# Layer norms normalised on GpSimd from an SBUF copy, with new constants for the order of the work

## The diff under test

VectorE now copies the centred values from their bank to SBUF as soon as the square is done ("aside"); that copy, no longer the product, frees the bank. GpSimd forms the product from SBUF. The copy lies in the place that the modulation writes afterwards. Besides, the scheduler's constants are other ones: the leads and lengths of the attentions, the block order in a few places, the share LIVELY for warm matmuls (0.45 to 0.72), how many filled bank pairs may queue for ScalarE and VectorE (9 and 9 to 2 and 3), AHEAD, and SOONER. L1c no longer takes its maxima in halves, and the first maxima pass of a pair waits only for the low parts of that pair.

```diff
--- before.py
+++ after.py
@@ -122,12 +122,13 @@
         self.of = self.j = self.first = None
 
 
-FIRST_SOONER = [0.0]
-LEAD = {"L0s": 31.0, "L0c": 9.0, "L1s": 15.5, "L1c": 13.5, "L2s": 28.5, "L2c": 9.0, "L3s": 20.0, "L3c": 11.5}
-LENGTH = {"L0s": 31.0, "L0c": 9.5, "L1s": 8.5, "L1c": 6.5, "L2s": 29.0, "L2c": 6.5, "L3s": 12.0, "L3c": 6.5}
-HALF_MAXIMA = ("L1c", "L1s", "L3c", "L3s")
+FIRST_SOONER = [0.0, -2.0]
+LOW_ON_POOL = 0
+LEAD = {"L0s": 31.0, "L0c": 12.5, "L1s": 13.5, "L1c": 18.0, "L2s": 28.5, "L2c": 9.5, "L3s": 18.5, "L3c": 11.0}
+LENGTH = {"L0s": 35.5, "L0c": 11.5, "L1s": 10.0, "L1c": 5.5, "L2s": 33.5, "L2c": 6.5, "L3s": 14.0, "L3c": 6.5}
+HALF_MAXIMA = ("L1s", "L3c", "L3s")
 HALF_SCORES = ()
-FF_LENGTH = [10.0, 17.0, 17.0, 12.0]
+FF_LENGTH = [9.0, 15.5, 17.5, 11.0]
 
 
 class Plan:
@@ -159,8 +160,8 @@
         return k
 
 
-WOVEN = ("c00 c01 c10 c11 c20 c21 c30 c31 n00 n01 n10 n11 n20 n21 n30 n31 k00 k01 k10 k11 k20 k21 k30 k31",
-         "c00 c01 c10 c11 c20 c21 c30 c31 n00 n01 n10 n11 n20 n21 n30 n31 k00 k01 k10 k11 k20 k21 k30 k31")
+WOVEN = ("c00 c01 c10 c11 c20 c21 c30 c31 n00 n01 n10 n11 n20 n21 n30 n31 k00 k01 k10 k11 k20 k30 k21 k31",
+         "c00 c10 c01 c11 c20 c21 c30 c31 n00 n01 n10 n11 n20 n21 n30 n31 k00 k01 k10 k11 k20 k21 k30 k31")
 
 
 def block_order():
@@ -193,18 +194,19 @@
     slot = pl.turn("ln", len(pl.ln_free))
     centre = pl.add("centre", "pe", key, 858, [src, pl.ln_free[slot]], banks=1, s=s)
     square = pl.add("square", "act", key, 494, [centre, pl.ln_free[slot]], s=s)
+    hold = pl.hqk_free[s % 2] if head else []
+    aside = pl.add("aside", "dve", key + 0.01, 602, [square, *hold], s=s)
     var = pl.add("var", "pe", key + 0.02, 858, [square], banks=1, s=s)
     log = pl.add("ln_log", "act", key + 0.04, 590, [var], s=s)
     rstd = pl.add("ln_exp", "act", key + 0.06, 536, [log], s=s)
-    normed = pl.add("normed", "dve", key + 0.08, 610, [rstd, centre], s=s)
+    normed = pl.add("normed", "pool", key + 0.08, 1264, [rstd, aside], s=s)
     made = None if head else pl.mod_set[0 if ln in ((0, 0), (0, 1)) else 2]
-    hold = pl.hqk_free[s % 2] if head else []
     h = pl.add("modulate", "act", key + 0.1, 1430 if head else 712, [normed, made, *hold], s=s)
-    log.frees, normed.frees = [var], [centre]
-    for st in (centre, square, var, log, rstd, normed, h):
+    log.frees, aside.frees = [var], [centre]
+    for st in (centre, square, aside, var, log, rstd, normed, h):
         st.slot, st.ln, st.head, st.src = slot, ln, head, src
         st.centre, st.square, st.var, st.log, st.rstd, st.normed = centre, square, var, log, rstd, normed
-        st.hold = hold
+        st.hold, st.aside = hold, aside
     square.hold, h.set_by = pl.ln_free[slot], made
     pl.ln_free[slot] = h
     if head:
@@ -238,8 +240,8 @@
         swap = pl.add("swap", "dve", key + 0.015, 110 + n * 1.04, [rot], G=G, a=a, s=s)
         add = pl.add("rope_add", "pool", key + 0.02, 60 + n * 2.3, [swap], G=G, a=a, s=s)
         hi = pl.add("hi", "act", key + 0.03, 70 + n * 0.95, [add, *hold], G=G, a=a, s=s)
-        if a.turned and cross_k is None:
-            lo = pl.add("lo_q", "pool", key + 0.04, 60 + n * 2.3, [hi, add], G=G, a=a, s=s)
+        if cross_k is None and (a.turned or G.n < LOW_ON_POOL):
+            lo = pl.add("lo_q", "pool", key + 0.04, 1115, [hi, add], G=G, a=a, s=s)
         else:
             lo = pl.add("lo", "dve", key + 0.04, 70 + n * 1.15, [hi, add], G=G, a=a, s=s)
         rot.frees = [fill] if p else []
@@ -576,9 +578,10 @@
     for k, (p, t) in enumerate(turns):
         key = tm + 0.85 * span * k / len(turns)
         for j in ((0, 1) if a.name in HALF_MAXIMA else (None,)):
-            fill = pl.add("max", "pe", key, mm, [*G.low, old2 and old2.parts], mode=mode, banks=2 if j is None else 1,
+            low = [x for x in G.low if x.p in (None, p)]
+            fill = pl.add("max", "pe", key, mm, [*low, old2 and old2.parts], mode=mode, banks=2 if j is None else 1,
                           G=G, p=p, t=t)
-            red = pl.add("reduce", "dve", key + 0.01, rd if j is None else 0.5 * rd + 37, [fill, old2 and old2.parts],
+            red = pl.add("reduce", "dve", key + 0.01, rd if j is None else 0.5 * rd + 30, [fill, old2 and old2.parts],
                          G=G, p=p, t=t)
             red.frees = [fill]
             fill.fill = red.fill = fill
@@ -676,12 +679,12 @@
 
     a, red = G.a, G.maxima[-1]
     red.frees = []
-    less = pl.add("less", "dve", key + 0.02, 740, [red], G=G, p=p)
+    less = pl.add("less", "dve", key + 0.02, 706, [red], G=G, p=p)
     less.frees, less.fill, less.red = [red.fill], red.fill, red
     ex = pl.add("exp", "act", key + 0.03, 580, [less], G=G, p=p, t=0)
     total = pl.add("total", "dve", key + 0.04, 707, [ex, pl.scale_last.get((G.par, p))], G=G, p=p)
     inverse = pl.add("inverse", "dve", key + 0.05, 110, [total], G=G, p=p)
-    scale = pl.add("scale", "pool", key + 0.06, 1450, [inverse], G=G, p=p)
+    scale = pl.add("scale", "pool", key + 0.06, 1174, [inverse], G=G, p=p)
     turn = pl.add("turn", "pe", tt, 8 * 109, [scale], banks=2, G=G, p=p)
     keep = pl.add("keep", "act", tt + 0.01, 905, [turn], G=G, p=p)
     keep.frees = [turn]
@@ -798,14 +801,14 @@
 SAME = dict(pe=0, act=150, dve=120, pool=110)
 ENGINES = ("pe", "act", "dve", "pool", "sp")
 MARGIN, OTHER_ROWS, ROWS_ISSUE = 30, 0.0, 16
-AHEAD, SPARE = 25.0, 2
-SOONER = {"values": -4.7, "less": 21.1, "keep": -4.9}
+AHEAD, SPARE = 39.0, 2
+SOONER = {"values": -4.7, "less": 21.1, "keep": -1.9, "rotate": 4.2, "hi": 3.0}
 MOST_WAITING = {"max": 3, "scores": 2}
 SWITCH_NS, SWITCH_KEY, TABLE_NS = 95, 2.0, 1285
 LOOK_BACK, WARM_NS = 3400.0, 216.0
-LIVELY = 0.45
+LIVELY = 0.72
 QUEUED = ("max", "scores", "turn", "project", "spread", "v")
-MOST_QUEUED = {"act": 9, "dve": 9}
+MOST_QUEUED = {"act": 2, "dve": 3}
 FREEING = 0.0
 WAITED = 0.0
 FF_URGENT = 30.0
@@ -1267,6 +1270,10 @@
 
         def bank(st):
             return banks[:, st.bank, :]
+
+        def put_aside(st):
+
+            return hqk[:, st.s % 2, 0, :] if st.head else hs[:, st.s, :]
 
         def halves(st):
 
@@ -1932,10 +1939,13 @@
                             spread_pick[:].rearrange("p (i c) -> p i c", c=32)
                         for which, (lo, hi) in ((0, (8, 24)), (1, (24, 32)), (2, (8, 16)), (2, (24, 32)), (3, (16, 24))):
                             last = nc.vector.tensor_copy(taken[:, which, :, lo:hi], picked[:, :, lo:hi])
-                    elif kind == "normed":
-                        if fresh("dve", st.rstd):
-                            dve.wait_ge(*done(st.rstd))
-                        last = nc.vector.tensor_tensor(ln[:, st.slot, :], bank(st.centre), ln[:, st.slot, :], ALU.mult)
+                    elif kind == "aside":
+                        if fresh("dve", st.square):
+                            dve.wait_ge(*done(st.square))
+                        for x in st.hold:
+                            if fresh("dve", x):
+                                dve.wait_ge(*done(x))
+                        last = nc.vector.tensor_copy(put_aside(st), bank(st.centre))
                     elif kind == "rotate":
                         if fresh("dve", pl.rope_sign):
                             dve.wait_ge(*done(pl.rope_sign))
@@ -2138,11 +2148,18 @@
                         n = N if st.cross_k is None else 4 * NC
                         last = nc.gpsimd.tensor_tensor(rope_buf[:, st.r, 0, 0:n], rope_buf[:, st.r, 0, 0:n],
                                                        rope_buf[:, st.r, 1, 0:n], ALU.add)
+                    elif kind == "normed":
+                        if fresh("pool", st.rstd):
+                            pool.wait_ge(*done(st.rstd))
+                        if fresh("pool", st.aside):
+                            pool.wait_ge(*done(st.aside))
+                        last = nc.gpsimd.tensor_tensor(ln[:, st.slot, :], put_aside(st), ln[:, st.slot, :], ALU.mult)
                     elif kind == "lo_q":
                         if fresh("pool", st.hi):
                             pool.wait_ge(*done(st.hi))
-                        last = nc.gpsimd.tensor_tensor(q_home(a, st.unit, st.p, 1), rope_buf[:, st.r, 0, :],
-                                                       q_home(a, st.unit, st.p, 0), ALU.subtract)
+                        to, hi = (q_home(a, st.unit, st.p, x) if st.part == "q" else qk[:, st.unit + st.p, 2 + x, :]
+                                  for x in (1, 0))
+                        last = nc.gpsimd.tensor_tensor(to, rope_buf[:, st.r, 0, :], hi, ALU.subtract)
                     elif kind == "scale":
                         if fresh("pool", st.inverse):
                             pool.wait_ge(*done(st.inverse))
```

## The computation

```python
def ln(x, eps):
    m = jnp.mean(x, axis=-1, keepdims=True)
    v = jnp.mean(jnp.square(x - m), axis=-1, keepdims=True)
    return (x - m) * jax.lax.rsqrt(v + eps)
...
h = ln(x) * (1 + scale) + shift
q, k, v = h @ wq, h @ wk, h @ wv          # cross-attention: k, v from the context
attn = softmax(q @ k.T * hd ** -0.5)      # 16 heads
x = x + gate * ((attn @ v) @ wo + bo)
...
x = x + gate * (act(ln_mod(x) @ w1 + b1) @ w2 + b2)
```

## Where the time went without the edit

| what | value |
|---|---|
| median of 3 runs | 2083.87 us (2083.23 to 2085.75) |
| the profiled execution | 2089.43 us, span 2087.6 us |
| mean granted TensorE clock | 0.979 |
| TensorE matmul (PE) | 2013.4 us busy, 96% |
| weight loads (PEld) | 774.2 us, 37% |
| VectorE (DVE) | 1411.1 us, 68% |
| ScalarE (ACT) | 1223.5 us, 59% |
| GpSimd (POOL) | 752.6 us, 36% |
| chain that ended last | PE 78%, DVE 12%, ACT 6%, issue 3%, POOL 1% |

### Profiler output for the unedited kernel

The page is one execution under the profiler, slowest core; times in us unless marked ns, Lnnn a source line. Parts: engine busy times, 40 slices in busy tenths (PEclk is TensorE's granted clock), DMA queues, the critical chain, the costliest instruction groups (busy, mean ns, idle before and its releaser), DMA issues.

```text
span 2087.6 us, 34222 instructions
## 1 busy us (share of the span) xinstructions
PE 2013.4 (96%) x14007; PEld 774.2 (37%) x14007; DVE 1411.1 (68%) x2231; ACT 1223.5 (59%) x1535; POOL 752.6 (36%) x464
## 2 busy tenths in 40 slices
PE   7999999999899999999999999999999999999998
PEld 3433333333445422223333333333335553222233
DVE  6787876775778789886564444554446567898763
ACT  3345444444467768777765444444456665677886
POOL 3476666656766400000003455444562120000010
PEclk8899999999899999999999999999999999999999
DMA  8000000000100020000000000000000000000000
GB/s 194 10 1 1 1 1 1 1 1 1 42 1 2 1 59 1 1 1 1 1 4 13 1 1 1 1 1 1 1 1 1 1 1 1 1 1 1 1 6 16
DMA packets 30268, 19.75 MB, mean 9 GB/s; under 512 B 21088, under 2 KB 27168, under 8 KB 29728
## 3 DMA queue, kind: packets, MB, share of 16 engines
q1 hardware_dynamic: 28992, 15.92, 3.1%
q10 hardware_dynamic: 1120, 1.64, 0.2%
HBM read 16.51 MB, written 1.05 MB: 8 GB/s over the span
## 4 chain that ended last, share of the span: by engine, by line
PE 78%; DVE 12%; ACT 6%; issue 3%; POOL 1%; DMA 0%; DVEq 0%; SPq 0%; ACTq 0%
PE banks L1602 13%; PE banks L1552 11%; PE banks L1579 10%; PE banks L1487 8%; DVE neg_max L2014 7%; PE banks L1637 5%; PE banks L1610 5%; PE banks L1655 4%; PE banks L1532 3%; PE banks L1662 3%; ACT probs L1825 3%; PE banks L1585 2%; PE banks L1560 2%; PE banks L1475 2%; PE banks L1470 2%
## 5 line engine op out<-in xcount | busy, mean ns | idle before, releaser
L2014 DVE TENSOR_REDUCE neg_max<-banks 128x1 f32<-128x512 f32 (+3 forms) x960 | 735.2, 804 | 248.3 <-PE banks L1552 246.7
L1825 ACT ACTIVATE probs<-banks 128x1024 f32<-128x1024 f32 (+1 forms) x576 | 572.8, 1025 | 300.8 <-PE banks L1585 225.1
L2160 POOL TENSOR_TENSOR probs<-probs 128x1024 f32<-128x1024 f32 x192 | 455.5, 2402 | 303.3 <-PE banks L1602 289.7
L1552 PE MATMUL banks<-qk 64*128 64x512 bf16 (+1 forms) x2048 | 345.1, 383 | 23.0 <-DVE neg_max L2014 16.1
L1579 PE MATMUL banks<-qk 64*128 64x512 bf16 (+1 forms) x2048 | 301.7, 382 | 6.1 <-ACT probs L1825 3.5
L2164 POOL TENSOR_TENSOR heads_out<-heads_out,recip 128x512 f32<-128x512 f32 x32 | 40.5, 1267 | 631.7 <-ACT recip L1841 631.7
L1602 PE MATMUL banks<-probs,vs 128*32 128x512 f32 x2048 | 246.2, 598 | 0.0
L1552 PEld LDWEIGHTS banks<-qk 64*128 64x128 bf16 (+1 forms) x2048 | 101.0, 94 | 264.3 <-DVE neg_max L2014 85.8
L2139 POOL TENSOR_TENSOR rope_buf<-rope_buf 128x512 f32<-128x512 f32 (+1 forms) x104 | 129.1, 1256 | 164.0 <-DVE rope_buf L1961 163.9
L1579 PEld LDWEIGHTS banks<-qk 64*128 64x128 bf16 (+1 forms) x2048 | 88.0, 93 | 228.1 <-issue 80.4
L1948 DVE TENSOR_TENSOR rope_buf<-banks,wide_cross 128x1024 f32<-128x1024 f32 x96 | 114.1, 1213 | 42.4 <-PE banks L1487 35.5
(11 more groups left out here) (179 smaller groups left out, 2704.0 us busy)
## 6 DMA issues: line engine op xcount, KB each, us to landing
wide_cross<-cross_in SPq DMA_DIRECT2D x2, 1536.0 KB, 7.3
region<-kept_in SPq DMA_DIRECT2D x2, 768.0 KB, 4.2
wide_self<-self_in SPq DMA_DIRECT2D x1, 1536.0 KB, 6.5
xs<-x_in SPq DMA_DIRECT2D x4, 256.0 KB, 9.3
wide_cross<-kept_in SPq DMA_DIRECT2D x2, 512.0 KB, 6.8
wide_self<-self_in SPq DMA_DIRECT2D x16, 64.0 KB, 7.2
wide_cross<-cross_in SPq DMA_DIRECT2D x16, 64.0 KB, 7.1
out<-xs SPq DMA_DIRECT2D x4, 256.0 KB, 2.5
```

What stands on the lines that cost most here:

```text
L1552: last = nc.tensor.matmul(to, q_side(G, st.p, ql)[rows, q * P:(q + 1) * P], k_side(G, st.p, kl)[rows, 0:nk], start=n == 0, stop=n == len(t ...
L1825: last = nc.scalar.activation(to, src, ACT.Exp, scale=a.scale)
L2014: last = nc.vector.tensor_reduce(to, src, AXIS_X, ALU.max, negate=True)
L2160: last = nc.gpsimd.tensor_tensor(so_far, so_far, probs[:, G.probs[st.p, st.t].slot, :, :], ALU.add)
```

## Expected

The prediction took TensorE, busy 2013.4 of 2087.6 us, to bound the kernel. From 2083.9 us it took 12 for the clock and 6 for idle time, added 4 for the norms: about 2070 us, between 2046 and 2093.

## Measured

The edit cost 0.73% of the run time.

| | median us | lowest to highest | runs |
|---|---|---|---|
| before | 2084.81 | 2082.48 to 2096.61 | 8 |
| after | 2104.98 | 2092.51 to 2107.42 | 8 |

The ratio is 1.0073, with a 95% interval of 1.0051 to 1.0095: the kernel became slower, by 20 us at the medians and by some 15 us (11 to 20) by the ratio, where 2070 us was predicted. The profiled execution after took 2097.38 us (span 2095.6 us, clock 0.985), so it is one of the faster ones of its kernel.

What follows compares the result with a forecast made beforehand.

Steps and rivals of the forecast that it cites:

- TensorE bounds the kernel: whole kernel: TensorE busy 2013.4 of 2087.6 us, so gains come only from 74 us idle or low-clock time.
- The layer norms cost 4 us in all: 52 layer norm chains, each 0.57 us longer plus a handover: 4 us lost in all, mostly in the narrow blocks.
- the norms run ahead of need: layer norms: results are ready before they are needed, so the longer chains were put down at only 4 us.
- VectorE no longer waits 39.6 us for the reciprocal deviation: layer norms on VectorE: the 39.6 us wait goes and a bank comes free before the variance matmul; no separate gain given.
- The higher warm threshold wins back 12 us of clock: TensorE's gaps: more warm matmuls beside the 57 there win back 12 of 19 us of low clock.
- the three stretches that the prediction named: three 50 us stretches at clock 0.83, 0.86 and 0.93, holding 8.5, 7.0 and 3.5 us of clock loss.
- Shorter queues and earlier first maxima take 6 us from the idle time: TensorE's 74 us of idle time: shorter queues of filled banks and earlier first maxima take 6 us from it.
- The strongest way to the other side: 52 chains 0.57 us longer in full, warm matmuls holding TensorE, less 12 us clock: about 2102 us; slower had chance 0.22.

## Review

### Why the prediction was wrong

The main cause of the slowdown is the moved layer norm. With the new constants kept and only the norm put back (the product on VectorE from the bank, no copy), the kernel took 2081.3 us instead of 2105.0; with the old constants kept and only the norm moved, 2113.1 us instead of 2085.8. Two sets of constants agree: 24 and 27 us at the medians, 22 us each by the ratios. The constants alone are a small gain, 4.5 us. So of the 35 us between the predicted 2070 and the measured 2105 us, 20 are the norm (4 us forecast, 24 measured) and 14 the constants (18 us of gain forecast, 4.5 measured); the rest is that the kernel before took 1 to 2 us more than the 2083.9 us from which the sum started.

Point by point:

- **TensorE bounds the kernel, and a gain must come from idle time or the clock.** This held as a frame. But idle time alone is the wrong account: warm matmuls turned it into busy time. Idle fell from 74.2 to 62.7 us, and warm matmuls rose from 18.5 to 56.4 us.
- **The layer norms cost 4 us in all.** This is the step that failed, by a factor of six. The single numbers were right: the copy takes 687 ns (the product took 685), GpSimd's product 1281 ns, and GpSimd's busy time rose by 69 us (65 forecast). The Trainium skill, "Trainium Architecture — The Big Picture", section "The five engines, in one table", gives streaming elementwise work on GpSimd as 2x slower than on VectorE; the trace comes near it, with 1281 against 685 ns. The reason given, that the norms run ahead of need, held as far as waiting goes: ScalarE stood 18.3 us for the product against 9.6 us with the norm put back, and 11.5 against 6.3 us with the old constants. These 9 and 5 us of one engine's waiting aren't the 24 and 27 us of the kernel. What failed was to price the move by the length of its chains alone, as if the rest stayed as it was. The order was made anew around the added copy, and every order with the copy in it was slower than the kernel before, by a ratio of 1.005 to 1.011 in five orders (the kernel after; the old constants; the product back on VectorE; the product planned with 610 ns; the product short and planned short). The one order with the new constants and no copy was faster, at 0.997.
- **Where the loss appears.** In the profile of the kernel after it is most of all at the end of block 2's cross-attention. The last feed-forward there started 14.7 us after its input was ready, against 1.2 us with the norm put back, with attention work put ahead of it and TensorE at half clock for 17.1 us. But its input was ready earlier than with the norm put back. And in two of the other orders, with the product planned with 610 ns and with it short and planned short, that feed-forward started after 1.9 us and the kernel still took 2101.9 and 2099.5 us. So the late start is one form of the loss in one order and not what the slow orders have in common.
- **VectorE no longer waits 39.6 us for the reciprocal deviation.** So it was, but the copy waits in its place, 34.2 us for the square. No time had been put on the bank that comes free earlier, and no run measures it alone.
- **The higher warm threshold wins back 12 us of clock.** In the three stretches that the prediction named the size came true: by the profiled executions their loss fell from 19 to 5 us. Over the whole kernel it did not, since other places lost, the 50 us from 1750 us on alone 10 us against 1.5 before. For the constants alone the 12 us were too low, and in the whole change the gain was zero. Taking span x (1 - clock) as the loss, medians over the executions, it was 39.6 us before, 17.7 us with the constants alone, 58.1 us with the norm alone, and 40.0 us with both. What the constants gave by the clock was gone again with the norm moved.
- **The clock gain was ascribed to the threshold.** The runs don't show that. With 166 of the 189 warm matmuls left out and all else in the same order the kernel took 2102.0 instead of 2105.0 us, no difference beside its spread of 26 us: the clock lost 6.2 us, the rest gained 9.8 us. So in that order these warm matmuls are worth about 6 us of clock, where the constants gave 22.
- **Shorter queues and earlier first maxima take 6 us from the idle time.** Not so, when the warm matmuls are counted with it. With the constants alone, idle and warm time together rose from 92.7 to 112.6 us (60.9 idle, 51.7 warm), and the span less its clock loss rose by 16 us.
- **The strongest way to the other side, 2102 us, by 52 chains that are 0.57 us longer and all exposed.** The time came close, the mechanism didn't hold as told. The time from a square's start to its product's end is 6.21 us on the mean in the kernel after and 6.07 us with the norm put back, 0.14 us apart, since the copy is made while the variance is worked out. And with the product cut to 64 columns (329 ns), in the same order of work, the kernel still took 2103.6 us. So that the time came close is luck. What the rival had right is that the moved steps cost when nothing makes room for them: put into the order of the kernel without them, with the copy made only where the product had been, they cost 46 to 50 us (2130.9 against 2081.3 us), with ScalarE standing 59.1 instead of 9.6 us for the product. There each chain is 1.30 us longer from the Exp's end to the product's end, in the kernel after 0.25 us.

Not settled is which of the moved steps costs the 24 us. It is little by the length of GpSimd's product: with 64 of the 512 columns formed, and planned with 320 ns, the kernel took 2099.5 us. Contention between VectorE and GpSimd doesn't show: with the norm moved VectorE was busy for 1429.9 us, with it put back for 1427.8 us, over the same 2199 operations. It is not GpSimd alone: with the product on VectorE again and only the copy kept, it took 2105.0 us, with 33 us more load on VectorE. The copy, the handovers and the order that this scheduler happens to make with them remain, and no run separates them, and small changes of the plan alone move the time by some microseconds: planning the product with 610 ns instead of 1264 gave 2101.9 us with a spread of 20 us.

### What to carry to other kernels

In a kernel whose order of work is made by a scheduler, a moved step isn't priced by how much longer it makes its chain: a step added and a step moved give another order everywhere. Try the move in several plans, and try it in the old order too, before a cause is named. When one profile shows a late start, look whether the other slow orders have it too before you call it the cause. Count idle time and filler matmuls as one sum, and the clock beside it. Before two changes are put together, run each alone: here one gave 22 us of clock and the other took 18 to 22 us.

### What the runs showed of the hardware

- Executions of one kernel differed by the granted clock. The kernel after took 2092.5 us at 0.989, 2097.4 at 0.985, 2102.8 at 0.982 and 2107.4 at 0.979; the span less its clock loss stayed within a few microseconds of 2064. A single profile of such a kernel can stand 8 us off its median. The Trainium skill, "Trainium Architecture — The Big Picture", section "What this means for kernel authors", says that TensorE runs at 1.2 or 2.4 GHz depending on recent activity; the traces agree in that every low stretch is at half speed.
- A granted clock of half speed lasted up to 30.7 us without a break (from about 874 us on, with 23 warm matmuls left of 189, in the slowest execution of that kernel, 2121.2 us), though TensorE was busy for 36.8 of the 39 us from 866 to 905 us. Busy time on the page doesn't tell whether the clock holds; what TensorE did before the fall at 1759 us in the kernel after were short matmuls of 32 rows, warm ones between them, and gaps of 0.2 us.
- GpSimd's product on 64 instead of 512 columns took 329 instead of 1281 ns, so as an estimate from these two about 0.19 us of it doesn't depend on the columns.
